# Every third batch of a routed-expert combine summed by TensorE and ScalarE in place of GpSimd

## The chip, the cores and the metric

The kernel runs on one core of one Trainium2 chip. The metric is the device time of one execution in microseconds, as the median of several runs. PE is TensorE, DVE VectorE, ACT ScalarE, Pool GpSimd and SP SyncE. The engines run side by side, each through its own list of instructions, and meet only at semaphores.

## What is computed

Sixteen sequences of 128 tokens with 256 channels go through a gated cross-attention and a gated transformer layer with grouped-query attention and 32 routed experts, 4 of them per token. The part that matters is the end of the last layer:

```python
hmid = jax.nn.silu(g) * u * cw[:, :, None]
moe_y = jnp.einsum('tei,eih->th', hmid, wed).reshape(B, S, H)
shared = jax.nn.silu(xn @ wsg) * (xn @ wsu) @ wsd
return resid2 + moe_y + shared
...
x = x + jnp.tanh(g_ffn[0]) * _L0_ffn_ref(...)
```

For each token the outputs of its four experts, already weighed, are added up and added to the rest of the sum, in float32.

## The kernel before

The kernel has three stages. The first two, cross-attention and self-attention with routing, leave `x1`, a tile of 128 tokens x 16 batches x 256 channels in SBUF, which holds everything but the experts' part; the shared expert is added to it on DVE early in the third (`add_shared`, semaphore `b_shared`, which counts to 16).

The third stage runs over 96 tiles of 128 routed rows. PE computes a tile with its expert's weights, ACT scales the result into `y_out`, and Pool scatters its 256-channel rows by an indirect DMA to `y_rows` in DRAM (line 1591), where the four rows of one token stand side by side. PE is through with this at about 937 us and Pool at about 940 us.

Then comes the combine, the last stage, in which the diff lies. When the last scatters have landed, SP issues sixteen loads (line 1153), one per batch, in order; each brings 128 tokens x 4 rows x 256 channels, 512 KB, into the batch's slot of `got` (the profile calls its memory `gu`) and raises the batch's semaphore `s_g[b]`. All sixteen slots are there at once, so no load waits for a sum. Summing a batch takes three dependent additions: halves of the four rows (512 wide, DVE line 1541 or Pool line 1604), the two that are left (256 wide, 1544 or 1607), and the result onto `x1` (256 wide, 1547 or 1610), where each waits for the one before by a semaphore. Before, batches 1, 4, 7, 10 and 13 were summed by Pool (`by_pool`), the other eleven by DVE, both in rising order. ACT's queue issues the sixteen stores of `x1` to the output, 128 KB each, strictly in the order of the batches (line 1399): ahead of each it waits for `b_comb` (DVE's batches) or `b_comb_p` (Pool's). At the end ACT waits until all stores have landed.

The order of the work is written out by hand; there is no planner. PE has its own tile of PSUM, eight banks of 128 x 512 float32 called `banks`, all free once the tiles are through. `ident` is the 128 x 128 identity, a part of the table `tab`.

Of the kernel before, what the change touches and what calls it, by code (L numbers as in the profile page):

```python
# [23 lines left out]
ALU = mybir.AluOpType  # L24
# [4 lines left out]
NB, S, H = 16, 128, 256  # L29
# [7 lines left out]
E, TOPK, I = 32, 4, 128  # L37
# [66 lines left out]
def later(b, n=1):  # L104

    return not isinstance(b, int) or b >= n


def build(nc, x, ctx_in, g_xattn, g_ffn, gamma, ln1_w, ln2_w, wq, wk, wv, wo, gate_wt, bias_e,
# [9 lines left out]
    with ExitStack() as stack:  # L119
        def sb(name, shape, dt=F32):  # L120
            return stack.enter_context(nc.sbuf_tensor(name, shape, dt))

        def bank(name, n=1):
            return stack.enter_context(nc.psum_tensor(name, [P, n, 512], F32))

        def sem(name):
            return stack.enter_context(nc.semaphore(name))
# [4 lines left out]
        ident = col["ident"]  # L132
# [9 lines left out]
        x1 = sb("x1", [P, NB, H])  # L142
# [13 lines left out]
        banks = bank("banks", 8)  # L156
# [8 lines left out]
        with ExitStack() as px:  # L165
# [65 lines left out]
            @block.sync  # L231
            def _(sp):
                sp.dma_start(x1[:, 0:QB, :], x[0:QB].rearrange("b s h -> s b h")).then_inc(s_x[0], 16)
                for i in range(1, 4):
                    sp.dma_start(x1[:, QB * i:QB * (i + 1), :],
                                 x[QB * i:QB * (i + 1)].rearrange("b s h -> s b h")).then_inc(s_x[i], 16)

                for b in range(NB):
                    store_parts(sp, b, b % RING)
                    if 1 <= b < NB - RING + 1:  # L240
                        sp.wait_ge(xs["k_split"], 4 * b)
                        sp.dma_start(ctx_sb[:, (b + 3) % RING], ctx_in[b + 3]).then_inc(s_ctx[(b + 3) % RING], 16)
                    load_stacks(sp, b, b % RING)
                    if b == 0:
                        sp.wait_ge(xs["blank"], 2)
                        sp.dma_start(x_rows[EMPTY_ROW:EMPTY_ROW + P], blank[:]).then_inc(s_blank0, 16)
                    for e in range(E // NB * b, E // NB * (b + 1)):
                        sp.dma_start(x_rows[e * REGION:e * REGION + BLANK].rearrange("(c p) h -> p c h", p=P),
                                     blank[:].unsqueeze(1).to_broadcast([P, BLANK // P, ROW])).then_inc(s_blank0, 16)
                sp.dma_start(gate_sb[:], gate_wt).then_inc(s_w, 16)  # L250
                for w_sb, w in ((wk_sb, wk), (wv_sb, wv), (wq_sb, wq)):
                    sp.dma_start(w_sb[:], w.rearrange("(t p) n -> p t n", p=P)).then_inc(s_w, 16)
# [371 lines left out]
        with ExitStack() as pf:  # L624
# [443 lines left out]
            def dve_shared_mul(dve, m):  # L1068
# [25 lines left out]
            got = gu[:].rearrange("p e t n -> p (e t n)")[:, 0:NB * TOPK * H].rearrange("p (b n) -> p b n", b=NB)  # L1094

            bs = {n: sem("b_" + n) for n in (
                "plan", "count", "tab", "tabp", "xtp", "xt", "gu", "silu", "hid", "htp",
                "ht", "y", "yo", "base", "sum", "comb", "sum_p", "comb_p", "planp", "held", "shared")}
            s_xl = [sem(f"s_xl{i}") for i in range(NX)]
            s_ys = [sem(f"s_ys{i}") for i in range(4)]  # L1100
            s_g = [sem(f"s_g{i}") for i in range(NB)]
# [2 lines left out]
            x_b, gu_b, h_b, y_b = (banks[:, 0], banks[:, 1]), (banks[:, 2], banks[:, 3]), (banks[:, 4], banks[:, 5]), \  # L1104
                (banks[:, 6], banks[:, 7])

            def by_pool(b):
                return b % 3 == 1 and b < NB - 1

            dve_batches = [b for b in range(NB) if not by_pool(b)]  # L1110
            pool_batches = [b for b in range(NB) if by_pool(b)]

            def in_loop(s):
                return not isinstance(s, int)
# [42 lines left out]
            def _(pe):  # L1157
# [124 lines left out]
                def down(s, j):  # L1282

                    if in_loop(s) or 2 <= s < TILES + 2:
                        pe.wait_ge(bs["hid"], s - 1)
                        if in_loop(s) or s >= 4:
                            pe.wait_ge(bs["ht"], s - 3)
                        nc.tensor.transpose(h_b[j % 2][:, 0:P], hid[:, j % 2], ident).then_inc(bs["htp"], 1)
                    if in_loop(s) or 3 <= s:
                        pe.wait_ge(bs["ht"], s - 2)  # L1290
                        if in_loop(s) or s >= 5:
                            pe.wait_ge(bs["yo"], s - 4)
                        e = expert_of(s - 3)
                        nc.tensor.matmul(y_b[(j - 1) % 2][:, 0:H], hid_t[:, (j - 1) % 2],
                                         dn[:, bass.ds(e, 1), :].rearrange("p a n -> p (a n)"), start=True, stop=True
                                         ).then_inc(bs["y"], 1)

                for s in range(TILES + SKEW):
# [2 lines left out]
                    up(s, s % NX)  # L1301
                    down(s, s % NX)

            @block.scalar
            def _(act):
                def body(b, u, prep=True, route=True, head=True):
# [85 lines left out]
                    step(s, s % 8)  # L1392

                for b in range(NB):
                    if by_pool(b):
                        act.wait_ge(bs["comb_p"], pool_batches.index(b) + 1)
                    else:
                        act.wait_ge(bs["comb"], dve_batches.index(b) + 1)
                    act.dma_start(out[b], x1[:, b, :]).then_inc(s_o, 16)
# [149 lines left out]
            @block.gpsimd  # L1549
            def _(pool):  # L1550
                def body(b, u, prep=True, route=True, head=True):
                    if route:
                        pool_rms(pool, b - 1)
                    blanks = later(b, 2)
                    if prep:
                        for r in range(5):
                            pool_rotate(pool, b + 1, 1 - u, r)
                            if blanks and r < TOPK:
                                pool_blank(pool, b - 2, u, r)
                    else:  # L1560
                        for k in range(TOPK):
                            pool_blank(pool, b - 2, u, k)
                    if route:
                        pool_copies(pool, b - 1, 1 - u)
                        pool_scatter(pool, b - 1, 1 - u)

                nc.gpsimd.memset(tick_p[:], 0.0).then_inc(fs["pool_init"], 1)
                pool.wait_ge(fs["pool_init"], 1)
                for r in range(5):
                    pool_rotate(pool, 0, 0, r)  # L1570
                body(0, 0, route=False)
                body(1, 1)
                body(2, 0)
                with pool.Fori(0, (NB - 6) // 2) as i:
                    body(2 * i + 3, 1)
                    body(2 * i + 4, 0)
                body(NB - 3, 1)
                body(NB - 2, 0, head=False)
                body(NB - 1, 1, prep=False, head=False)
                pool_rms(pool, NB - 1)  # L1580
                pool_copies(pool, NB - 1, 1)
                for k in range(TOPK):
                    pool_blank(pool, NB - 2, 0, k)
                pool_scatter(pool, NB - 1, 1)

                def put(s, j, i):
                    pool.wait_ge(bs["yo"], s + 1)
                    if in_loop(s) or s:
                        pool.wait_ge(bs["held"], s)
                    hold_p(3 + 2 * TOPK + i % 2).then_inc(bs["held"], 1)  # L1590
                    nc.gpsimd.indirect_dma_start(  # L1591
                        out=y_rows, out_offset=bass.IndirectOffsetOnAxis(ap=xt_int[:, j, H:H + 1].bitcast(U32), axis=0),
                        in_=y_out[:, i], in_offset=None, bounds_check=Y_ROWS - 1, oob_is_err=False).then_inc(s_ys[i], 16)

                for s in range(NX):
                    put(s, s % NX, s % 4)
                with pool.Fori(0, TILES // NX - 1) as n:
                    for j in range(NX):
                        put(NX * n + NX + j, j, j % 4)

                pool.wait_ge(bs["shared"], NB)
                for n, b in enumerate(pool_batches):
                    pool.wait_ge(s_g[b], 16)
                    nc.gpsimd.tensor_tensor(got[:, b, 0:2 * H], got[:, b, 0:2 * H], got[:, b, 2 * H:4 * H], ALU.add
                                            ).then_inc(bs["sum_p"], 1)
                    pool.wait_ge(bs["sum_p"], 2 * n + 1)
                    nc.gpsimd.tensor_tensor(got[:, b, 0:H], got[:, b, 0:H], got[:, b, H:2 * H], ALU.add
                                            ).then_inc(bs["sum_p"], 1)
                    pool.wait_ge(bs["sum_p"], 2 * n + 2)
                    nc.gpsimd.tensor_tensor(x1[:, b, :], x1[:, b, :], got[:, b, 0:H], ALU.add).then_inc(bs["comb_p"], 1)  # L1610


# [32 lines left out]
```

## Time and profile before

| what | value |
|---|---|
| median of 3 runs | 979.86 us (979.03 to 980.05) |
| the profiled execution | 979.12 us |
| its span, first to last instruction | 977.3 us |
| busy over the span: PE, DVE, ACT, Pool | 851.9, 639.5, 448.0, 496.6 us |
| sixteen loads of the last stage | 512 KB each, issued 941.6 to 949.8 us |
| sixteen stores | 128 KB each, issued 946.9 to 971.5 us |

Times within the span count from its start. The busy shares over the whole span say little about the last stage, which is 36 us long: PE and ACT do no work in it, so a stage like this is read from its own stretch. Matmul durations overlap, since PE is pipelined, and one float32 matmul shows up as two records. A number in square brackets behind an operation is how long its engine had been idle before it and what ended that. The granted clock is a share of TensorE's full speed, 2.4 GHz; 0.50 is 1.2 GHz.

### The profile page before, as it was taken

How to read it: one execution, taken by the hardware profiler on the slowest of the kernel's cores; microseconds unless marked ns; L12 is line 12 of the kernel's file. 1: busy time of each engine (PE TensorE's matmuls, PEld its weight loads, DVE VectorE, ACT ScalarE, POOL GpSimd, SP SyncE). 2: the span in 40 equal slices, each digit the busy share in tenths (PEclk: the TensorE clock that was granted, in tenths of full speed). 3: DMA queues.
4: the chain of work that ended last, by engine and by line, in shares of the span. 5: the costliest groups of instructions: out<-in, count | busy, mean ns of one | idle time of the engine just before them, and what ended most of it. 6: DMA issues, size and time to landing. Idle time of an engine off the chain costs nothing.

```text
span 977.3 us, 19888 instructions
## 1 busy us (share of the span) xinstructions
PE 851.9 (87%) x5733; PEld 627.5 (64%) x5733; DVE 639.5 (65%) x1499; ACT 448.0 (46%) x1432; POOL 496.6 (51%) x679
## 2 busy tenths in 40 slices
PE   0699999996699999999999999999997899999930
PEld 0244444442588888888888888888775677777720
DVE  5477777774556788777788787788734353343337
ACT  1144433332065555566555566555573354555420
POOL 7444444410222555555555555665544366666654
PEclk9999999999889999999999999999999899999975
DMA  7766666660940111011111011111313744444446
GB/s 213 189 175 172 170 172 172 161 205 1 297 150 6 39 38 42 31 49 43 43 38 43 32 43 43 43 44 40 114 45 105 215 144 126 128 124 125 126 166 270
DMA packets 77834, 107.08 MB, mean 110 GB/s; under 512 B 11206, under 2 KB 60621, under 8 KB 77520
## 3 DMA queue, kind: packets, MB, share of 16 engines
q1 hardware_dynamic: 61248, 74.14, 27.0%
q0 software_dynamic: 10560, 24.80, 7.2%
q10 hardware_dynamic: 5968, 7.42, 2.4%
q8 instruction: 30, 0.49, 0.2%
q14 instruction: 28, 0.23, 0.1%
HBM read 62.73 MB, written 47.77 MB: 113 GB/s over the span
## 4 chain that ended last, share of the span: by engine, by line
PE 38%; DVE 12%; issue 10%; POOL 9%; DMA 3%; ACT 2%; POOLq 1%; DVEq 0%; SPq 0%; ACTq 0%
PE banks L719 11%; PE banks L760 11%; POOL y_rows L1591 6%; PE banks L733 5%; DVE r_sin L864 4%; PE banks L749 4%; PE banks L742 2%; POOL tick_p L616 2%; PE banks L1277 1%; ACT pn L825 1%; DVE r_cos L864 1%; DMA y_rows<-y_out,wkv_sb 1%; PE banks L730 1%; DMA wkv_sb<-x_rows 1%; DVE gu L1541 1%
## 5 line engine op out<-in xcount | busy, mean ns | idle before, releaser
L978 POOL TENSOR_TENSOR gu<-r_cos,r_sin 128x512 f32<-128x512 f32 x80 | 102.2, 1278 | 169.2 <-DVE r_sin L864 169.2
L719 PE MATMUL banks<-h_t,wq_sb 128*128 128x128 f32 x1024 | 127.6, 278 | 4.4 <-DVE r_sin L864 4.1
L719 PEld LDWEIGHTS banks<-h_t,wq_sb 128*128 128x128 f32 x1024 | 120.5, 192 | 16.8 <-DVE r_sin L864 9.2
L548 ACT ACTIVATE probs<-banks 128x1024 f32<-128x1024 f32 x64 | 65.5, 1023 | 136.7 <-PE banks L480 136.7
L326 DVE TENSOR_REDUCE negmax<-banks 128x2 f32<-128x512 f32 x128 | 84.6, 684 | 53.7 <-PE banks L445 52.0
L760 PE MATMUL banks<-wo_sb,gu 128*128 128x256 f32 x512 | 117.0, 381 | 0.0
L1591 POOL DMA_INDIRECT y_rows<-y_out,wkv_sb x96 | 95.9, 998 | 41.2 <-POOL tick_p L616 36.3
L864 DVE TENSOR_TENSOR r_sin<-banks,tab 64x512 f32<-64x512 f32 x160 | 110.1, 688 | 5.0
L1277 PE MATMUL banks<-gu,xt_t 128*128 x384 | 103.2, 392 | 0.1
L760 PEld LDWEIGHTS banks<-wo_sb,gu 128*128 128x128 f32 x512 | 94.7, 190 | 11.8 <-ACT gu L838 0.2
L816 ACT ACTIVATE pr<-banks,fnegmax 128x128 f32<-128x128 f32 x256 | 90.1, 368 | 18.5 <-DVE fnegmax L875 18.5
L825 ACT ACTIVATE pn<-pr,rsums 128x128 f32<-128x128 f32 x256 | 82.4, 404 | 22.2 <-DVE rsums L882 22.2
L864 DVE TENSOR_TENSOR r_cos<-banks,tab 128x512 f32<-128x512 f32 x80 | 54.9, 686 | 44.4 <-PE banks L719 37.4
L1520 DVE TENSOR_TENSOR hid<-banks,gate_act 128x128 f32<-128x128 f32 x96 | 28.0, 291 | 78.9 <-ACT gate_act L1369 77.4
L838 ACT COPY gu<-banks 128x512 f32<-128x512 f32 x64 | 37.5, 586 | 90.0 <-PE banks L749 89.8
L1003 POOL DMA_INDIRECT x_rows<-xn,islot x64 | 62.5, 976 | 24.3 <-issue 24.3
L733 PEld LDWEIGHTS banks<-gu 128*128 128x128 f32 x512 | 68.5, 195 | 7.5 <-issue 5.0
L1277 PEld LDWEIGHTS banks<-gu,xt_t 128*128 128x128 f32 x384 | 66.5, 193 | 9.9 <-issue 3.7
L616 POOL TENSOR_TENSOR tick_p<-tick_p 128x1 f32<-128x1 f32 x188 | 40.0, 213 | 64.3 <-ACT y_out L1381 31.7
L733 PE MATMUL banks<-gu 128*128 128x128 f32 x512 | 68.8, 278 | 0.0
L749 PE MATMUL banks<-p_t,v_sb 128*128 128x512 f32 x128 | 65.9, 597 | 0.1
L1369 ACT ACTIVATE gate_act<-banks 128x128 f32<-128x128 f32 x96 | 26.6, 277 | 84.3 <-PE banks L1277 84.3
(175 smaller groups left out, 1653.0 us busy)
## 6 DMA issues: line engine op xcount, KB each, us to landing
wkv_sb<-x_rows SPq DMA_DIRECT2D x96, 129.0 KB, 2.1
x_rows<-blank SPq DMA_DIRECT2D x32, 258.0 KB, 4.7
gu<-y_rows SPq DMA_DIRECT2D x16, 512.0 KB, 10.7
q_stack<-q_dram SPq DMA_DIRECT2D x32, 192.0 KB, 3.7
k_stack<-k_dram SPq DMA_DIRECT2D x32, 192.0 KB, 4.1
dn<-in_wed SPq DMA_DIRECT2D x1, 4096.0 KB, 23.9
k_dram<-k_parts SPq DMA_DIRECT2D x48, 64.0 KB
q_dram<-q_parts SPq DMA_DIRECT2D x48, 64.0 KB
```

Of the source, the lines that this page charges most:

```text
L326: nc.vector.tensor_reduce(negmax[:, :, h:h + 1].rearrange("p t a -> p (t a)"), sc_b[h % 2].rearrange("p (t l) -> p t l", t=2), AX.X, ALU.m ...
L548: nc.scalar.activation(probs[:, unit], t_b[unit % 2].rearrange("p j (t l) -> p j t l", t=2), ACT.Exp, scale=XD ** -0.5).then_inc(xs["exp"], 1)
L719: last = nc.tensor.matmul(pj_b[c % 2][:, j * S:(j + 1) * S], w[:, t, at:at + D], h_t[:, t], start=(t == 0), stop=(t == KT - 1))
L733: last = nc.tensor.matmul(s_b[g % 2][:, j * S:(j + 1) * S], q_t[:, u, g * GQ + j], k_t[:, u, g], start=False, stop=(j == GQ - 1))
L749: nc.tensor.matmul(o_b, v_sb[:, u, g * D:(g + 1) * D], p_t[:].rearrange("p h s -> p (h s)"), start=True, stop=True).then_inc(fs["otp"], 1)
L760: last = nc.tensor.matmul(m_b[:, 0:H], o_t[:, h], wo_sb[:, h], start=(h == 0), stop=(h == HQ - 1))
L816: nc.scalar.activation(pr[:, g % 2, j], s_b[g % 2][:, j * S:(j + 1) * S], ACT.Exp, bias=negmax[:, g % 2, j:j + 1], accum_out=sums[:, g % 2 ...
L825: nc.scalar.activation(pn[:, j], pr[:, g % 2, j], ACT.Copy, scale=rsums[:, j:j + 1]).then_inc(fs["norm"], 1)
L864: nc.vector.tensor_tensor(dst[to:to + n].rearrange("p (h s) -> p h s", h=GQ), bank[at:at + n].rearrange("p (h s) -> p h s", h=GQ), col[tab ...
L978: nc.gpsimd.tensor_tensor(dst.rearrange("p h s -> p (h s)"), r_cos[:], r_sin[:], ALU.add).then_inc(fs["rope"], 1)
L1277: last = nc.tensor.matmul(gu_b[(j - 1) % 2][:, 0:2 * I], xt_t[:, (j - 1) % 2, t], gu[:, bass.ds(e, 1), t, :].rearrange("p a n -> p (a n)") ...
L1591: nc.gpsimd.indirect_dma_start(out=y_rows, out_offset=bass.IndirectOffsetOnAxis(ap=xt_int[:, j, H:H + 1].bitcast(U32), axis=0), in_=y_out[ ...
```

## The change

Batches 1, 4, 7, 10 and 13 are now summed by PE: for each, five matmuls with the identity as the stationary operand add the four expert rows and the batch's part of `x1` into one PSUM bank per batch (banks 0 to 4), and ACT copies the bank to `x1`, waits for its own copy and issues the batch's store. Pool has nothing left to do after its last scatter. DVE's eleven batches, the loads and the order of the stores are as they were.

```diff
@@ -1095,7 +1095,7 @@
 
             bs = {n: sem("b_" + n) for n in (
                 "plan", "count", "tab", "tabp", "xtp", "xt", "gu", "silu", "hid", "htp",
-                "ht", "y", "yo", "base", "sum", "comb", "sum_p", "comb_p", "planp", "held", "shared")}
+                "ht", "y", "yo", "base", "sum", "comb", "sum_pe", "comb_act", "planp", "held", "shared")}
             s_xl = [sem(f"s_xl{i}") for i in range(NX)]
             s_ys = [sem(f"s_ys{i}") for i in range(4)]
             s_g = [sem(f"s_g{i}") for i in range(NB)]
@@ -1104,11 +1104,11 @@
             x_b, gu_b, h_b, y_b = (banks[:, 0], banks[:, 1]), (banks[:, 2], banks[:, 3]), (banks[:, 4], banks[:, 5]), \
                 (banks[:, 6], banks[:, 7])
 
-            def by_pool(b):
+            def by_pe(b):
                 return b % 3 == 1 and b < NB - 1
 
-            dve_batches = [b for b in range(NB) if not by_pool(b)]
-            pool_batches = [b for b in range(NB) if by_pool(b)]
+            dve_batches = [b for b in range(NB) if not by_pe(b)]
+            pe_batches = [b for b in range(NB) if by_pe(b)]
 
             def in_loop(s):
                 return not isinstance(s, int)
@@ -1301,6 +1301,13 @@
                     up(s, s % NX)
                     down(s, s % NX)
 
+                pe.wait_ge(bs["shared"], NB)
+                for n, b in enumerate(pe_batches):
+                    pe.wait_ge(s_g[b], 16)
+                    for k in range(TOPK):
+                        nc.tensor.matmul(banks[:, n, 0:H], ident, got[:, b, k * H:(k + 1) * H], start=(k == 0), stop=False)
+                    nc.tensor.matmul(banks[:, n, 0:H], ident, x1[:, b, :], start=False, stop=True).then_inc(bs["sum_pe"], 1)
+
             @block.scalar
             def _(act):
                 def body(b, u, prep=True, route=True, head=True):
@@ -1392,8 +1399,11 @@
                     step(s, s % 8)
 
                 for b in range(NB):
-                    if by_pool(b):
-                        act.wait_ge(bs["comb_p"], pool_batches.index(b) + 1)
+                    if by_pe(b):
+                        n = pe_batches.index(b)
+                        act.wait_ge(bs["sum_pe"], n + 1)
+                        nc.scalar.copy(x1[:, b, :], banks[:, n, 0:H]).then_inc(bs["comb_act"], 1)
+                        act.wait_ge(bs["comb_act"], n + 1)
                     else:
                         act.wait_ge(bs["comb"], dve_batches.index(b) + 1)
                     act.dma_start(out[b], x1[:, b, :]).then_inc(s_o, 16)
@@ -1598,17 +1608,6 @@
                     for j in range(NX):
                         put(NX * n + NX + j, j, j % 4)
 
-                pool.wait_ge(bs["shared"], NB)
-                for n, b in enumerate(pool_batches):
-                    pool.wait_ge(s_g[b], 16)
-                    nc.gpsimd.tensor_tensor(got[:, b, 0:2 * H], got[:, b, 0:2 * H], got[:, b, 2 * H:4 * H], ALU.add
-                                            ).then_inc(bs["sum_p"], 1)
-                    pool.wait_ge(bs["sum_p"], 2 * n + 1)
-                    nc.gpsimd.tensor_tensor(got[:, b, 0:H], got[:, b, 0:H], got[:, b, H:2 * H], ALU.add
-                                            ).then_inc(bs["sum_p"], 1)
-                    pool.wait_ge(bs["sum_p"], 2 * n + 2)
-                    nc.gpsimd.tensor_tensor(x1[:, b, :], x1[:, b, :], got[:, b, 0:H], ALU.add).then_inc(bs["comb_p"], 1)
-
 
 def kernel(x, ctx_2048, g_xattn, g_ffn, L0_xattn_gamma, L0_ffn_ln1_w, L0_ffn_ln2_w, L0_ffn_wq, L0_ffn_wk, L0_ffn_wv,
            L0_ffn_wo, L0_ffn_gate_w, L0_ffn_bias_e, L0_ffn_weg, L0_ffn_weu, L0_ffn_wed, L0_ffn_wsg, L0_ffn_wsu,
```

How the instructions stand on ACT at the end of the program: the first five stores before the change. `out_x` is the output, and the semaphore in brackets is the one that the row waits for (`b_comb` from DVE, `b_comb_p` from Pool).

```order
L1399 DMA out_x<-x1 128x256 [waits b_comb]
L1399 DMA out_x<-x1 128x256 [waits b_comb_p]
L1399 DMA out_x<-x1 128x256 [waits b_comb] x2
L1399 DMA out_x<-x1 128x256 [waits b_comb_p]
```

The same place after the change, with `b_sum_pe` from PE and `b_comb_act` from ACT itself:

```order
L1409 DMA out_x<-x1 128x256 [waits b_comb]
L1405 COPY x1<-banks 128x256 [waits b_sum_pe]
L1409 DMA out_x<-x1 128x256 [waits b_comb_act]
L1409 DMA out_x<-x1 128x256 [waits b_comb] x2
L1405 COPY x1<-banks 128x256 [waits b_sum_pe]
L1409 DMA out_x<-x1 128x256 [waits b_comb_act]
```

A copy now stands ahead of the store of each of the five batches, in the queue that also issues every other store.

PE at its end, after against before: `gu` is the batch's slot of `got`, `tab` the identity, and `s_g1` is raised by the load of batch 1.

```order
 L1294 MATMUL banks<-dn,hid_t 128x256
+L1308 MATMUL banks<-gu,tab 128x256 [waits s_g1,b_shared]
+L1308 MATMUL banks<-gu,tab 128x256 x3
+L1309 MATMUL banks<-x1,tab 128x256
+L1308 MATMUL banks<-gu,tab 128x256 [waits s_g4]
+L1308 MATMUL banks<-gu,tab 128x256 x3
+L1309 MATMUL banks<-x1,tab 128x256
```

Three more groups like these follow, for batches 7, 10 and 13. They stand behind all of PE's other work, and each waits for one load.

## Rows read from the trace of the kernel before

**Rows 1.** Busy time in three stretches of the last stage; columns in the first line

```profile
core 0: us, PE busy (x) PEld busy (x) DVE busy (x) ACT busy (x) POOL busy (x), PEclk, DMA share, GB/s
950.00:955.00 5.00, 0.00 (x0) 0.00 (x0) 4.86 (x7) 0.00 (x0) 3.20 (x3) 0.50 1.03 406
965.00:967.80 2.80, 0.00 (x0) 0.00 (x0) 2.73 (x4) 0.00 (x0) 2.64 (x3) 0.50 1.00 377
967.80:971.50 3.70, 0.00 (x0) 0.00 (x0) 3.53 (x7) 0.00 (x0) 0.34 (x1) 0.50 0.33 113
```

**Rows 2.** Chain that ended last, 940 to 978 us, shares by line

```profile
by line: DVE gu L1541 25.0%; DVE gu L1544 19.6%; DVE x L1547 16.5%; DMA gu<-y_rows 14.0%; DMA y_rows<-y_out,wkv_sb 5.6%; SPq L1153 2.0%; issue 1.7%; SPq L1151 0.1%
```

**Rows 3.** Work in order of time, last stage: start us, us, engine, line, operation

```profile
946.61 1.39 POOL L1604 TENSOR_TENSOR gu<-gu 128x512 f32<-128x512 f32 x1 [6.22 <-DMA gu<-y_rows]
...
955.12 1.80 POOL L1604 TENSOR_TENSOR gu<-gu 128x512 f32<-128x512 f32 x1 [1.39 <-DMA gu<-y_rows]
955.83 1.37 DVE L1544 TENSOR_TENSOR gu<-gu 128x256 f32<-128x256 f32 x1
956.99 0.79 POOL L1607 TENSOR_TENSOR gu<-gu 128x256 f32<-128x256 f32 x1
957.23 0.83 DVE L1547 TENSOR_TENSOR x<-x,gu 128x256 f32<-128x256 f32 x1
...
964.72 1.43 POOL L1604 TENSOR_TENSOR gu<-gu 128x512 f32<-128x512 f32 x1 [1.49 <-DMA gu<-y_rows]
...
969.86 0.68 DVE L1541 TENSOR_TENSOR gu<-gu 128x512 f32<-128x512 f32 x1
970.58 0.42 DVE L1544 TENSOR_TENSOR gu<-gu 128x256 f32<-128x256 f32 x1
971.04 0.42 DVE L1547 TENSOR_TENSOR x<-x,gu 128x256 f32<-128x256 f32 x1
971.50 0.34 ACTq L1399 DMA_DIRECT2D out_x<-x  x1
```

**Rows 4.** Groups by line, DVE, 940 to 978 us: busy us, mean ns | idle before

```profile
L1541 DVE TENSOR_TENSOR gu<-gu 128x512 f32<-128x512 f32 x11 | 10.8, 981 | 11.1 <-DMA gu<-y_rows 11.1
L1544 DVE TENSOR_TENSOR gu<-gu 128x256 f32<-128x256 f32 x11 | 7.8, 706 | 0.4
...
L1547 DVE TENSOR_TENSOR x<-x,gu 128x256 f32<-128x256 f32 x11 | 6.7, 608 | 0.4
```

**Rows 5.** Loads of the last two batches: issue duration, starts, time to landing

```profile
L1153 SPq DMA_DIRECT2D gu<-y_rows x2: 1101/1192/1283, 948.5 to 949.8; - x2
...
DMA to landing us min/median/max: 17.7/17.9/18.0
```

**Rows 6.** DMA queues, 937 to 978 us: packets, MB, share of 16 engines

```profile
q1 hardware_dynamic: 2304, 8.39, 52.1%
q10 hardware_dynamic: 2304, 2.10, 14.8%
```

**Rows 7.** Stores issued from 968 us on: issue duration, starts

```profile
L1399 ACTq DMA_DIRECT2D out_x<-x x4: 338/338/444, 968.5 to 971.5; - x4
```

**Rows 8.** Order of time, PE: full clock (748.76), half clock (761.70)

```profile
748.76 2.86 PE L1049 MATMUL banks<-dn,r_sin 128*128 128x256 f32 x12 [0.32 <-DVE r_sin L1072]
...
761.70 1.91 PE L1277 MATMUL banks<-gu,xt_t 128*128 x4
```

**Rows 9.** ACT's copies from PSUM, line 1059: duration ns min/median/max

```profile
L1059 ACT ACTIVATE r_cos<-banks x8: 376/383/403, 725.5 to 748.8; 128x256 f32<-128x256 f32 x8
```

**Rows 10.** Stretches around PE's clock changes; columns as in rows 1

```profile
708.00:710.00 2.00, 0.47 (x4) 0.47 (x5) 0.74 (x3) 1.80 (x8) 1.67 (x3) 1.00 0.33 118
710.00:712.00 2.00, 2.00 (x13) 1.79 (x11) 0.69 (x3) 2.00 (x10) 1.80 (x4) 0.65 0.19 70
760.00:762.00 2.00, 1.29 (x5) 0.90 (x6) 0.49 (x2) 0.00 (x0) 0.00 (x0) 0.50 1.07 308
764.00:766.00 2.00, 2.00 (x10) 1.61 (x9) 0.68 (x3) 0.41 (x2) 0.00 (x0) 0.69 1.08 308
941.00:943.00 2.00, 0.00 (x0) 0.00 (x0) 0.00 (x0) 0.00 (x0) 0.00 (x0) 0.50 0.36 33
```

## The prediction, made before the changed kernel ran

> **What bounds the kernel now.** I read the time by stretches first, then the chain of waits, then single rows of the last stage, because the diff touches nothing ahead of it. In the last stage sixteen loads (SP's queue) bring each batch's four expert rows per token into `got`, DVE or Pool sums them onto `x1`, and ACT's queue stores the batch. What the reader is to see in the stretches [rows 1]: until about 967.8 us the DMA engines are full (share 1.00 and above, some 400 GB/s) and DVE is full too (4.86 of 5.00 us); from 967.8 to 971.5 the DMA share is only 0.33 while DVE is still 3.53 of 3.70 us busy. So the loads set the pace, and at the end it is DVE that is late. The chain that ended last says the same [rows 2]: over the last 38 us its largest shares are the three DVE lines, 25.0, 19.6 and 16.5%, and the loads have 14.0%.
>
> Why DVE is late is in the single rows [rows 3]. With Pool idle one batch is 0.68, 0.42 and 0.42 us (969.86 to 971.46, 1.60 us with the gaps between dependent steps; the store is issued at 971.50). With Pool in its own sums the same DVE operations take 1.37 us (a 256-wide add started at 955.83, while Pool's 512-wide add ran from 955.12 to 956.92) and 0.83 us (957.23, beside Pool's next one). The means over the eleven DVE batches are 981, 706 and 608 ns [rows 4], against 0.68, 0.42 and 0.42 alone. DVE thus spends 10.8 + 7.8 + 6.7 = 25.3 us for what would take 11 x 1.52 = 16.7 us: 8.6 us are lost to Pool's operations.
>
> **The loads' own end.** The last load was issued at 949.8 and landed 18.0 us later, at 967.8; the one before, 948.5 + 17.7 = 966.2 [rows 5]. Batch 13, the last of the moved batches, landed just before Pool took it at 964.72 [rows 3]. Between batch 7 (955.12) and batch 13 six loads landed in 9.60 us, 1.60 us each. DVE alone needs 1.60 us for a batch at most, and has only 11 of every 16, so without the slow-down it waits for loads instead of the reverse.
>
> **The change part by part.**
>
> Removed: Pool's fifteen additions, and with them the slow-down of DVE. DVE's code and order stay. Batch 14, landed at 966.2, is then done by about 967.8, just as batch 15 lands. Its sums start 0.05 us later, take 1.60, and the store goes out 0.04 us after: 967.8 + 1.69 = 969.5, against 971.50. That is 2.0 us, the most this part can give, since the loads are not shortened by anything here. Not the 8.6 us of DVE: 6.6 of these become waiting for loads.
>
> Given back: stores now come earlier, and before the last load has landed they share the DMA engines with it. Sixteen stores took 14.8% of the 41 us between 937 and 978, so 0.38 us of all engines each; a load 52.1% of 41 over 16 = 1.34 us [rows 6]. Before, the stores of batches 12 to 15 were all issued at 968.5 or later [rows 7], after the last load. Afterwards batch 12 (landed at about 963.1) is stored before 965, and one store more competes with the loads: 0 us if the loads keep their lead, 0.76 if two stores get fully ahead. I take one, 0.35 us. Last load 968.15, last store issued at 969.85.
>
> Added on PE: five groups of five 128x256 f32 matmuls with the identity as the stationary side, after everything PE has. Six such matmuls took 2.86 us at 2.4 GHz (twelve records, two per matmul [rows 8]), so a group is 5/6 x 2.86 = 2.4 us. At 1.2 GHz two took 1.91 us with their drain [rows 8]. The upper end for a group is 2.5 x 1.91 = 4.8 us, which counts the drain two and a half times. The lower end takes one drain d and a spacing s of records that doubles at half clock: 11 s + d = 2.86 and 3 x 2 s + d = 1.91 give s = 0.19, d = 0.77, and for ten records 9 x 0.38 + 0.77 = 4.2 us. I take 4.6, since s by the full-clock row alone (2.86 / 12 = 0.24) is nearer the upper end. PE's clock is at half when the first group starts: it is 0.50 at 941 to 943, where PE has had nothing to do since 937 [rows 10]. Nothing else is queued on PE, so nobody waits behind its new waits but ACT.
>
> Added on ACT: five copies of 128x256 from PSUM, 0.38 us each by the same shape [rows 9], each followed by a wait of ACT for its own copy, about 0.05 us. Behind them in ACT's queue stand the stores of the next two batches, which can't leave before the PE batch. That is the one new coupling at the end: stores of 14 and 15 stand behind PE's batch 13. With batch 13 at 964.72 + 0.35 and PE at 2.4 us, PE is done at 967.5, the copy at 968.0, stores of 13 and 14 go by 968.5, and the store of 15 finds its queue free at 969.85, with 1.3 us to spare. So PE and ACT cost nothing as long as a group takes under about 3.7 us. Cover that hides them: DVE's work on 14 and 15.
>
> The number of instructions of the earlier 940 us is the same on every engine, the semaphores only change names; I take 0 for it.
>
> **The sum.** The profiled execution took 979.12 us, its span 977.3, and the last store was issued at 971.50, 5.8 us before the span's end; that tail stays. Change: 969.85 - 971.50 = -1.65 us. Against the median of 979.86 this gives 978.2 (the profiled execution would be 977.5). What a measurement of this kernel can tell from no change is about 0.2%, here 1.96 us, so this gain lies just inside it. Bounds of this case: 977.7 (nothing given back, with a few tenths of scatter) to 978.7 (two stores ahead).
>
> **The clock, row against rule.** PE works here in bursts between landings. The rows show both sides [rows 10]: with PE 1.29 of 2.00 us busy at 760 to 762 the clock was still 0.50, and it rose at 764 to 766 (0.69 in the mean), with PE busy for all 2.00 us; and where PE had 0.47 us of work between 708 and 710 it fell within 710 to 712 although PE was then busy. In the new stage the first group alone (4.2 us or more at half clock, next landing 3.8 to 4.8 us later) keeps PE nearly always busy, so I expect the clock to rise in the first or second group, and perhaps to fall again between the 2.4 us bursts. The Trainium skill, page TensorE: Matmul & The Clock Gate, section HAM oscillation — how this bites in real kernels, describes just such a kernel, with matmul bursts shorter than the waits for the next load, in which the array is back at the half clock for every burst. By that rule all five groups run at 1.2 GHz and the sum is that of the first rival below, 979.3 in place of 978.2.
>
> **Rivals.**
>
> PE at half clock throughout. Groups of 4.6 us starting at 946.6 (Pool's first start, [rows 3]) run back to back at first, since batch 4 lands under 4 us later: the fifth ends at 946.65 + 5 x 4.6 = 969.65. Copy and waits 0.5, then three stores that start 0.34 us apart [rows 7]: the last is issued at 970.85, a gain of 0.65 us only: 979.2 to 979.3 us. With 4.2 it is 978.9 (then 964.72 + 0.35 + 4.2 decides), with 4.8 there is no gain left. For it: the clock's fall between bursts at 708 to 712. Against: while groups are slow PE is nearly always busy, which is what brought the clock up at 764, and one fast group late is enough. Chance 0.20.
>
> PE becomes the bound, slower than before. If a group takes longer than the landings' spacing, each group starts later than the last, and all stores queue behind. The place is PE's line from batch 1 to 13. From 5 T = 971.5 - 1.2 - 946.65 it eats the whole gain at T = 4.73 us, and from T = 5.13 it is slower by more than 0.2%. The price if the odd fifth matmul costs as much as a pair, 3 x 1.91 = 5.73 us: last group ends at 975.3, last store 976.5, 5.0 us later than now: 984.9 us. Chance 0.07. Against: all rows at half clock stand below 4.8 us a group.
>
> The change doesn't do what it says for DVE. If DVE's long operations came from the full DMA and not from Pool, they stay and the end stays at 971.5: 979.9 us. For it: both fill the same 20 us. Against: 955.83 is long by just the time that Pool's operation still had to run. Chance 0.06.
>
> **How the numbers follow.** Forecast 0.67 at 978.2, with 0.28 of it under 977.9 (the loads keep their lead, or some scatter helps) and 0.39 above; half clock 0.20 at 979.3, no effect on DVE 0.06 at 979.9, PE bound 0.07 at 981.8 and more. Faster by over 0.2%: 0.29; within 0.2%: 0.38 + 0.20 + 0.06 = 0.64; slower: 0.07. A range of 977.5 to 979.6 holds the forecast and most of the half-clock case, 0.85 with little lost at both ends, so about 8 in 10.
>
> **What would show it.** DVE's three lines at 0.68, 0.42 and 0.42 us in all eleven batches, with idle time released by the loads: right on the slow-down. The last load landing at 968.0 to 968.3: right on the given-back part. The last chain ending through load 15 and DVE, and not through PE and ACT: right on the cover. PE groups of 2.4 us at the end, ACT's copies near 0.38 us. Wrong it would be if the last DVE sum ended before 969.5, if the three last stores left together right behind a PE copy, or if PE's groups began later than their loads landed.

## The result and the profile after

The changed kernel takes 974.9 us (median of 5 runs, 972.35 to 975.5), the kernel before 979.38 us (5 runs, 978.79 to 980.05): ratio 0.9946, 95% interval 0.9934 to 0.9957. In a second measurement it was 975.7 us (4 runs) against 981.9 us (21 runs), ratio 0.9944 (0.9924 to 0.9964). The two medians of the first measurement lie 4.5 us apart; the ratio is worked out from the single runs, and 0.54% of 979.4 us is 5.3 us. So the change brings some 5.3 us, where 1.65 us had been forecast.

Since the first 940 us differ from one trace to the next (the changed kernel's first load of the last stage came at 940.0 us in one and at 942.8 in another), everything below is counted from that first load. It is issued at 941.59 in the trace of before and at 940.03 in the one after.

| from the first load's issue, us | before | after |
|---|---|---|
| last load has landed | 26.3 | 26.6 |
| last store issued | 29.9 | 28.3 |
| last store has landed | 31.6 | 30.0 |
| end of the span | 35.7 | 30.4 |

Most of the gain lies between the third row and the fourth: the 4.1 us from the last store's landing to the end are now 0.4 us.

The stretches after the change, as in [rows 1]: the DMA engines are full until 966.7, and the last row shows that no compute engine works between the last store's issue and the end.

```profile
945.00:950.00 5.00, 4.90 (x12) 3.96 (x13) 3.38 (x7) 0.26 (x1) 0.00 (x0) 0.50 1.02 403
950.00:955.00 5.00, 4.42 (x19) 3.53 (x18) 3.03 (x7) 0.48 (x2) 0.00 (x0) 0.93 1.03 413
955.00:960.00 5.00, 2.24 (x6) 1.53 (x6) 3.30 (x7) 0.37 (x1) 0.00 (x0) 0.75 1.04 410
960.00:965.00 5.00, 4.88 (x13) 3.43 (x12) 2.81 (x6) 0.37 (x1) 0.00 (x0) 0.56 1.04 404
965.00:966.70 1.70, 1.05 (x5) 0.57 (x4) 1.52 (x3) 0.37 (x1) 0.00 (x0) 1.00 0.97 340
966.70:968.40 1.70, 0.00 (x0) 0.00 (x0) 1.55 (x4) 0.00 (x0) 0.00 (x0) 1.00 0.52 178
968.40:970.50 2.10, 0.00 (x0) 0.00 (x0) 0.00 (x0) 0.00 (x0) 0.00 (x0) 1.00 0.18 64
```

The same DVE groups as in [rows 4]: all three at the durations that they have alone, 17.0 us in sum against 25.3, and 17.3 us of waiting for loads where there were 11.1.

```profile
L1551 DVE TENSOR_TENSOR gu<-gu 128x512 f32<-128x512 f32 x11 | 7.6, 691 | 17.3 <-DMA gu<-y_rows 17.3
L1554 DVE TENSOR_TENSOR gu<-gu 128x256 f32<-128x256 f32 x11 | 4.7, 425 | 0.4
L1557 DVE TENSOR_TENSOR x<-x,gu 128x256 f32<-128x256 f32 x11 | 4.7, 425 | 0.4
```

The last load, answering to [rows 5]: issued at 948.3, landed 18.4 us later, at 966.7.

```profile
L1153 SPq DMA_DIRECT2D gu<-y_rows x2: 1077/1284/1492, 946.8 to 948.3; - x2
...
DMA to landing us min/median/max: 18.3/18.3/18.4
```

PE's groups, ACT's copies and the end in order of time. The start of each row is in us from the span's start, then its length. PE's five groups ran 945.10 to 949.70, 949.50 to 952.42, 953.00 to 955.42, 958.18 to 962.82 and 962.94 to 966.05; the copy of the last one is over at 966.46, the store of batch 13 goes at 966.49, that of 14 at 966.9, and batch 15's DVE sum, which ends at 968.31, is the last thing that anything waits for.

```profile
945.10 3.75 PE L1308 MATMUL banks<-gu,tab 128*128 128x256 f32 x8 [10.02 <-DMA gu<-y_rows]
...
948.64 1.06 PE L1309 MATMUL banks<-x,tab 128*128 128x256 f32 x2
...
953.00 1.99 PE L1308 MATMUL banks<-gu,tab 128*128 128x256 f32 x8 [0.58 <-DMA gu<-y_rows]
...
954.83 0.59 PE L1309 MATMUL banks<-x,tab 128*128 128x256 f32 x2
...
958.18 3.78 PE L1308 MATMUL banks<-gu,tab 128*128 128x256 f32 x8 [2.76 <-DMA gu<-y_rows]
...
961.76 1.06 PE L1309 MATMUL banks<-x,tab 128*128 128x256 f32 x2
...
962.94 2.68 PE L1308 MATMUL banks<-gu,tab 128*128 128x256 f32 x8
...
966.09 0.37 ACT L1405 COPY x<-banks 128x256 f32<-128x256 f32 x1 [2.86 <-PE banks L1309]
...
966.49 2.19 ACTq L1409 DMA_DIRECT2D out_x<-x  x3
...
967.89 0.42 DVE L1557 TENSOR_TENSOR x<-x,gu 128x256 f32<-128x256 f32 x1
```

What ended the span before is in a view that the prediction does not use: the source view of line 624, where every engine's program ends. There each engine has a DRAIN and then meets the others at a barrier of semaphores. Its columns are engine queue, operation, count, duration in ns min/median/max, first and last start. Before, with Pool's last addition (order of time) and the landing of the last store (source view of line 1399) below it:

```profile
L624 POOLq EVENT_SEMAPHORE  x2: 17/17/17, 977.1 to 977.2; - x2
...
L624 POOLq DRAIN  x1: 9731/9731/9731, 967.3 to 967.3; - x1
L624 DVEq DRAIN  x1: 464/464/464, 971.1 to 971.1; - x1
L624 ACTq COMPARE_BRANCH  x1: 38/38/38, 973.2 to 973.2; - x1
L624 ACTq DRAIN  x1: 8/8/8, 973.4 to 973.4; - x1
...
967.36 0.78 POOL L1610 TENSOR_TENSOR x<-x,gu 128x256 f32<-128x256 f32 x1
...
DMA to landing us min/median/max: 1.7/1.7/1.7
```

Pool's drain began at 967.3, while its last addition was still to run (to 968.14), and took 9731 ns: to 977.05, 8.9 us after that addition. Only then come the barrier's semaphores, 977.1 to 977.2, and the span's end at 977.3. ACT, which had waited for all stores, was through at 973.4. After the change:

```profile
L624 POOLq EVENT_SEMAPHORE  x2: 17/17/17, 970.3 to 970.4; - x2
L624 POOLq DRAIN  x1: 10676/10676/10676, 937.1 to 937.1; - x1
...
L624 DVEq DRAIN  x1: 464/464/464, 967.9 to 967.9; - x1
L624 ACTq COMPARE_BRANCH  x1: 38/38/38, 970.1 to 970.1; - x1
L624 ACTq DRAIN  x1: 8/8/8, 970.3 to 970.3; - x1
```

Pool's drain is even longer, 10676 ns, but it begins at 937.1 and is over at 947.7, under the loads. ACT's own drain at 970.3 is now the last one.

### The profile page after: what moved, and what is told of

Same layout as the page of the kernel before. It is cut to its first block, busy times and chain, and to the rows that moved or that the text cites. A ratio compares the mean times of both kernels' runs of the same rounds, so it can differ in the third digit from the quotient of the medians.

```text
span 970.5 us, 19978 instructions
## 1 busy us (share of the span) xinstructions
PE 868.5 (89%) x5783; PEld 640.2 (66%) x5783; DVE 633.5 (65%) x1499; ACT 450.1 (46%) x1437; POOL 480.3 (49%) x664
## 4 chain that ended last, share of the span: by engine, by line
PE 40%; issue 10%; POOL 9%; DVE 9%; DMA 4%; ACT 2%; SPq 1%; POOLq 1%; DVEq 0%; ACTq 0%
PE banks L719 12%; PE banks L760 11%; POOL y_rows L1601 6%; PE banks L733 5%; PE banks L749 4%; DVE r_sin L864 4%; PE banks L742 2%; DMA gu<-y_rows 2%; POOL tick_p L616 2%; PE banks L1277 1%; DMA y_rows<-y_out,wkv_sb 1%; DVE r_cos L864 1%; PE banks L730 1%; ACT pn L825 1%; POOL x_rows L1003 1%
## 5 line engine op out<-in xcount | busy, mean ns | idle before, releaser
L1376 ACT ACTIVATE gate_act<-banks 128x128 f32<-128x128 f32 x96 | 26.6, 277 | 84.6 <-PE banks L1277 84.6
```

## The experiments

The theory after the result (theory 1) has two gains. First, Pool's drain at the end of the program takes some 8.9 us from the end of Pool's last instruction and used to end last; without work in the last stage Pool drains under the loads (5.78 - 2.13 = 3.65 us, the tail from the last store's issue to the end, before and after). Second, DVE, no longer slowed, ends 1.6 us earlier. The rivals: scatter of the first stages, relief of DVE alone, or a drain that depends on Pool's arithmetic. All ratios below are against the kernel before on the same chip; "end" is the span's end, and it and the last store's issue are counted from the first load's issue. All times are in us.

| kernel | ratio (95%) | Pool's last instruction to end of its drain | last store issued | end |
|---|---|---|---|---|
| before | 1 | 8.9 | 29.9 | 35.7 |
| after | 0.9946 (0.9934 to 0.9957) | 8.9 | 28.3 | 30.4 |
| changed kernel again | 0.9944 (0.9924 to 0.9964) | 8.9 | 28.2 | 30.3 |
| one late Pool operation | 0.9999 (0.998 to 1.0019) | 8.9 | 28.2 | 35.7 |
| one late Pool wait | a single run | 8.9 (from the wait's end) | 28.0 | 35.6 |
| before, early drain | 0.9969 (0.9952 to 0.9985) | 0.1 | 30.9 | 33.1 |
| before, batch 13 on DVE | 0.9965 (0.9953 to 0.9977) | 8.9 | 29.6 | 31.7 |
| Pool's sums beside, drained | 0.9984 (0.9971 to 0.9996) | 0.1 | 30.9 | 33.0 |
| all sixteen on DVE | 0.9941 (0.992 to 0.9962) | 8.9 | 28.3 | 30.4 |
| all on DVE, stores on SP | 0.9958 (0.9942 to 0.9975) | 8.9 | 28.2 | 30.4 |
| changed, stores on SP | 0.996 (0.9946 to 0.9973) | 8.9 | 28.6 | 30.8 |

**The changed kernel again.**

> The changed kernel once more, for its scatter and a second trace. Theory 1 (Pool's drain at the end of the program was what ended last before; it is hidden now): the time from the last store's issue to the end of the span is again about 2.1 us, against 5.8 us before, and the time 974.9 us, within 1.5. Theory 2 (the gain beyond the foreseen 1.65 us is scatter of the first stage, which began 1.3 us earlier in the profiled run): 977 to 978 us, and a tail of 2 us in this trace only by chance.

The tail was 2.1 us again (last store issued at 970.94, end at 973.1), the first load came at 942.79, and the ratio stayed. Theory 2 has fallen: the gain does not come from a first stage that happened to be short.

**One tiny operation of Pool at the end.** Added behind Pool's scatters in the changed kernel:

```diff
+                pool.wait_ge(s_g[NB - 1], 16)
+                nc.gpsimd.memset(tick_p[:, 0:1], 0.0).then_inc(bs["held"], 1)
```

> The changed kernel with one tiny operation on Pool (a one-column memset) that waits for the last load. Theory 1 (Pool's drain takes some 8.9 us from the end of Pool's last instruction, whatever that is): last load at about 966.7 of a 970.5 us span, so Pool is through at 975.8 and the time is 5.3 us longer than the changed kernel's, about 980.2 us. Theory 2 (relief of DVE from Pool plus scatter): one tiny operation costs nothing, 974.9 us. Theory 3 (the drain's length depends on the amount of Pool's preceding work, fifteen additions): the drain is short here, 975 to 976 us.

A memset of 0.09 us costs the whole gain: the end moved from 30.4 to 35.7 us, the ratio to 0.9999. DVE was as fast as in the changed kernel, and the last store was issued as early. Pool's drain and the memset:

```profile
L624 POOLq DRAIN  x1: 9029/9029/9029, 969.2 to 969.2; - x1
...
969.24 0.09 POOL L1612 MEMSET tick_p<- 128x1 f32 x1 [27.66 <-DMA gu<-y_rows]
```

969.22 + 9.03 = 978.25, which is 8.9 us after the memset's end at 969.33. Fifteen additions or one memset give the same 8.9 us, so theory 3 has fallen too.

**A bare wait of Pool** for the last load, without the memset.

> The changed kernel with a bare wait of Pool for the last load, and no operation behind it. If the drain's 8.9 us begin only when Pool's list has come to it: from the first load's issue to the span's end 35.6 us as with the one tiny operation (the changed kernel has 30.4). If it is an operation of Pool, and not its waiting, that brings the drain in late: 30.4 us.

```profile
L624 POOLq DRAIN  x1: 8882/8882/8882, 968.5 to 968.5; - x1
```

The end is at 35.6 us. The drain's time runs from when Pool's list comes to it, idle as Pool was before.

**The kernel before with an early drain.** One line behind the last scatter of the kernel before:

```diff
+                pool.drain()
```

> The kernel before with an explicit drain of Pool right behind its last scatter, where it is hidden by the loads. Theory 1a (every drain of Pool costs about 8.9 us anew): 979.4 us, the final drain is as long as before; the early drain ends at about 949, so Pool's first sum comes some 2 us later but it catches up. Theory 1b (the drain's length is owed to the scatters and is paid once): the final drain is under 1 us, the tail shrinks from 5.8 to 2.2 us, 975.8 us. Theory 2 (relief of DVE alone): 979.4 us.

The first row is the drain at the program's end, the second the one that was added:

```profile
L624 POOLq DRAIN  x1: 1158/1158/1158, 968.9 to 968.9; - x1
...
L1601 POOLq DRAIN  x1: 10676/10676/10676, 941.4 to 941.4; - x1
```

The final drain was over 0.08 us after Pool's last addition (970.02 to 970.10), and the end came 2.6 us earlier than before (33.1 against 35.7; ratio 0.9969) with Pool still doing its sums. That is theory 1b: the length is owed to the scatters and is paid once. It is not the whole 3.65 us. The early drain held Pool until 952.1, four of its five sums then ran back to back, and DVE's operations beside them took 26.2 us in sum in place of 25.3; DVE fell behind its loads, and its last store went at 30.9 in place of 29.9.

**Batch 13 on DVE** in the kernel before: `b % 3 == 1 and b < NB - 3` in `by_pool`.

> The kernel before with batch 13 summed by DVE instead of Pool, so that Pool's last addition ends at about 963.2 instead of 968.1 us. Theory 1: the drain ends at 972.1 and is hidden; DVE has one batch more but is not slowed after 963, so its last sum ends at about 971.3 and the span at 973.5, 3.8 us shorter: 975.6 us. Theory 2 (relief of DVE alone, tail of 5.8 us kept): 979.2 us.

```profile
L624 POOLq DRAIN  x1: 9734/9734/9734, 965.6 to 965.6; - x1
...
L624 ACTq DRAIN  x1: 8/8/8, 975.9 to 975.9; - x1
```

Pool's last addition ended at 966.39 and its drain at 975.30, behind the last store's issue at 973.97 but before ACT's own drain at 975.9. End at 31.7 us, 4.0 us less than before; 3.8 had been expected. The measured ratio, 0.9965, is 3.4 us. Moving one batch, with no new engine, gives two thirds of the gain by the ratios and three quarters by the traces.

**Pool's sums beside those of PE**, in the changed kernel, behind an early drain; Pool's fifteen additions write to a tile that nobody reads, and the output is made by the other engines:

```diff
+                pool.drain()
+                pool.wait_ge(bs["shared"], NB)
+                spare = wq_sb[:, 0]
+                for n, b in enumerate(pe_batches):
+                    pool.wait_ge(s_g[b], 16)
...
+                    nc.gpsimd.tensor_tensor(spare[:, 0:2 * H], got[:, b, 0:2 * H], got[:, b, 2 * H:4 * H], ALU.add
+                                            ).then_inc(bs["held"], 1)
...
```

> The changed kernel, and Pool again makes the same fifteen additions of the same sizes at the same times, but into a spare tile, behind an explicit drain right after its last scatter. The sums of PE and ACT are the ones used. This brings back the slowing of DVE without the long last drain. Theory 1 (two separate gains, 3.65 us of drain and 1.6 us of DVE): DVE's means again 0.9 to 1.0, 0.7 and 0.6 us, first load to last store 29.9 us, tail 2.1: first load to end 32.0, ratio 0.996. Theory 2 (DVE's slowing costs nothing once the drain is hidden): 30.4 us and 0.9945.

```profile
L1551 DVE TENSOR_TENSOR gu<-gu 128x512 f32<-128x512 f32 x11 | 10.2, 924 | 11.0 <-DMA gu<-y_rows 11.0
...
L1554 DVE TENSOR_TENSOR gu<-gu 128x256 f32<-128x256 f32 x11 | 8.9, 805 | 0.4
...
L1557 DVE TENSOR_TENSOR x<-x,gu 128x256 f32<-128x256 f32 x11 | 7.2, 659 | 0.4
```

DVE is slow again: 26.3 us in sum for the same eleven batches against 17.0. The last store is issued at 30.9 and the end is at 33.0, 2.6 us more than in the changed kernel. So the slowing has a price of its own; it is 1.6 us as the kernel before had it, and 2.6 us here and in the early-drain kernel, where Pool starts its sums late. The 32.0 of the expectation left that out. The ratio, 0.9984, is 1.6 us below the kernel before; the 2.7 us of the traces lie at the edge of its interval. That interval and the changed kernel's lie apart, so this price is clear of the scatter.

**All sixteen batches on DVE**, `return False` in `by_pe`.

> All sixteen batches summed by DVE; nothing on Pool, PE or ACT in the last stage but the stores. Theory 1 (the whole gain is that Pool is out of the last stage: its drain hidden, DVE at full speed): DVE needs 16 x 1.52 = 24.3 us against some 24 us of landings, so it ends 1.65 us after the last load as in the changed kernel: ratio 0.994 to 0.995, first load to last store 28.2 to 28.5 us, tail 2.1. Theory 2 (PE and ACT have to take a third of the sums for the gain): the last store comes 3 us or more later, 0.998 or above.

```profile
L1551 DVE TENSOR_TENSOR gu<-gu 128x512 f32<-128x512 f32 x16 | 11.0, 686 | 10.1 <-DMA gu<-y_rows 10.1
L1554 DVE TENSOR_TENSOR gu<-gu 128x256 f32<-128x256 f32 x16 | 6.8, 425 | 0.6
L1557 DVE TENSOR_TENSOR x<-x,gu 128x256 f32<-128x256 f32 x16 | 6.8, 424 | 0.6
```

DVE has 24.6 us of work, with gaps of a few hundredths only, and still ends 1.6 us after the last load's landing, as in the changed kernel: last store at 28.3, end at 30.4, ratio 0.9941. PE and ACT are not needed for any of the gain. What the change did for the time was to take the sums from Pool; to whom it gave them made no difference here. It is as fast as the changed kernel within the intervals, with fewer instructions, and of all versions tried none is better.

**Stores of batches 10 to 14 on SP's queue**, first with all sums on DVE, then with the changed kernel's five on PE (there SP waits for ACT's copy):

```diff
+                for b in range(10, NB - 1):
+                    sp.wait_ge(bs["comb"], b + 1)
+                    sp.dma_start(out[b], x1[:, b, :]).then_inc(s_o, 16)
```

> All sixteen batches on DVE, and the stores of batches 10 to 14 issued on SP's queue, behind the loads, store 15 alone on ACT's. Stores that no longer share the DMA engines with the loads bring the last load forward: three stores at 0.38 us, so about 1.1 us; DVE's last batch and the tail follow: first load to end 29.3 us in place of 30.4, ratio 0.993 to 0.9935. If the five stores after the last load take longer than DVE's 1.65 us and the tail together, the tail grows and the time is that of all sixteen on DVE, 0.9945.

> The changed kernel (five batches on PE and ACT) with the stores of batches 10 to 14 issued on SP's queue behind the loads, store 15 on ACT's. With all sixteen on DVE these stores brought nothing, since DVE was busy without a gap; here DVE has eleven batches and waits for loads. If stores ahead of the last load are what delays it: last load about 1 us earlier, first load to end 29.4 us against 30.4 in the changed kernel, ratio 0.9935. If the loads' own rate sets it: 30.4 us, 0.9945.

Nothing was gained. With all on DVE the last batches stand back to back; the last load landed at 972.7, just when DVE was through with batch 14, and the end stays at 30.4:

```profile
972.70 0.69 DVE L1554 TENSOR_TENSOR gu<-gu 128x512 f32<-128x512 f32 x1
...
974.34 0.34 ACTq L1412 DMA_DIRECT2D out_x<-x  x1
```

With PE's help DVE waits for loads, and the last load landed 18.6 us after its issue, at 972.1, which is 26.9 us after the first one's issue (26.4 to 26.7 in the six traces of the changed kernel, two as it is and four with something added on Pool). But the edit did not take the stores out of the last load's way. The rows give packets, MB and share of the engines from the first load's issue to the last load's landing; q10 is ACT's queue and q1 SP's. The first is the kernel before, the second the changed kernel, the third the kernel before with the early drain, and the last two are this run, with a row of its stretches behind them:

```profile
q10 hardware_dynamic: 1698, 1.55, 17.0%
...
q10 hardware_dynamic: 1823, 1.66, 17.9%
...
q10 hardware_dynamic: 1435, 1.31, 14.8%
...
q1 hardware_dynamic: 2696, 8.75, 82.6%
q10 hardware_dynamic: 1436, 1.31, 14.0%
...
965.00:970.00 5.00, 4.36 (x14) 3.07 (x14) 3.05 (x6) 0.37 (x1) 0.00 (x0) 0.73 1.03 404
```

The loads are 8.39 MB, so 0.36 MB of the stores on SP's queue had moved before the last load had landed; with ACT's 1.31 that is 1.67 MB, as much as in the changed kernel. So this run does not test whether stores ahead of the last load delay it by 0.38 us each. The other traces lean that way without settling it: the last load landed at 25.4 us with 1.31 MB of stores moved by then (early drain), at 26.3 with 1.55 (before) and at 26.6 with 1.66 (after), but at 26.7 with 1.55 in the run with Pool's sums beside.

**What the drain's length follows.** Two single runs of the changed kernel with one more `pool.drain()`: between the self-attention stage and the 96 scatters, and after 48 of the 96 (the loop over `put` cut in two).

> The changed kernel with an explicit drain of Pool between the self-attention stage (126 indirect DMAs of Pool) and the 96 scatters of the expert stage. If the drain's length grows with the number of indirect DMAs since the one before: about 5 us for the early drain, and 3.9 us for the last one after Pool's last scatter, in place of 8.9. If it is the same whenever there were any: 8.9 us both times. The time is then that of the changed kernel or a few us longer, since the early drain may hold up the first scatter.

The first row is the drain at the end, the second the added one:

```profile
L624 POOLq DRAIN  x1: 9682/9682/9682, 940.3 to 940.3; - x1
...
L1605 POOLq DRAIN  x1: 6086/6086/6086, 745.5 to 745.5; - x1
```

The last scatter ended at 942.10, the drain at 950.00: 7.9 us for 96 scatters. The early one ended 2.5 us after the last scatter of its stage (749.08), for 124 indirect DMAs: the trace shows 64 and 60 of the two kinds, and not the 126 of the expectation. Neither of the two expectations came true: the length depends on what was issued since the last drain, but not in one proportion for both stages.

> The changed kernel with an explicit drain of Pool in the middle of its 96 scatters of the expert stage, so that 48 are left for the last drain. With a drain between the self-attention stage and the 96 scatters the last one took 7.9 us from the end of the last scatter. If the length grows with the scatters since the drain before: about 4 us here. If it is 8 us whenever there are some tens of them: 7.9 us again.

The drain at the end, and the last scatter:

```profile
L624 POOLq DRAIN  x1: 5768/5768/5768, 944.5 to 944.5; - x1
...
945.25 1.00 POOL L1601 DMA_INDIRECT y_rows<-y_out,wkv_sb  x1 [0.16 <-issue]
```

944.5 + 5.77 = 950.25 is 4.0 us after the last scatter's end (946.25). 48 scatters of the expert stage leave 4.0 us and 96 leave 7.9 us: 0.08 us each. The drain in the middle, with 124 + 48 indirect DMAs before it, ended 5.6 us after its last scatter and held Pool with PE's tiles behind it; the first load of the last stage came at 947.5 us, and the run took 979.7.

## Why the prediction was wrong, point by point

**DVE is slowed by Pool: right.** 0.69, 0.42 and 0.42 us in all eleven batches after; with Pool's additions brought back beside the same work they were 0.92, 0.80 and 0.66 us again.

**The last load stays, and 0.35 us are given back: about right in size, its reason not settled.** It landed 26.6 us after the first one's issue against 26.3, and between 26.4 and 26.7 in the six traces of the changed kernel with and without additions on Pool, so 0.1 to 0.4 us were given back. By then 1.66 MB of stores had moved in place of 1.55, which is nearly the one store more that the prediction took. That this is what delayed the load is not shown.

**Last store 1.65 us earlier: right.** 29.9 to 28.3, 1.6 us. By itself it would have brought nothing: with the store as early and Pool's drain late, as in the run with one tiny operation, the ratio is 0.9999.

**PE and ACT are hidden: right.** A group at half clock took 4.6 us, as taken, and one at full clock 2.4. The granted clock rose in the second group, fell in the wait before the fourth and rose in the fifth (0.50 at 945 to 950, 0.93, 0.75, 0.56 and 1.00 in the rows above). PE was through with batch 13 at 966.05, 1.8 us before DVE's last addition began, so the clock decided nothing. The Trainium skill, page TensorE: Matmul & The Clock Gate, section HAM oscillation — how this bites in real kernels, tells of a kernel whose matmul bursts are shorter than its waits for the next load and which starts every burst at the half clock. This trace agrees for the fourth group, after a wait of 2.8 us, and not for the third, after 0.6 us; its groups of 2.4 to 4.6 us are mostly longer than the waits between them, which is not the page's case.

**"That tail stays": this is the step that failed.** The 5.8 us between the last store's issue and the span's end were carried over whole, as if they belonged to the store. Of these 1.7 us were the store, 0.4 ACT's end and the barrier, and the rest, 3.65 us, was the wait for Pool's drain: 968.14 + 8.9 = 977.05. The sum asked who was late among the engines that work, and DVE was; but the program ends with the last engine that is through with its drain, and that was Pool. The chain of waits [rows 2] did not name it either, since it was followed back from the last working instruction, with the drain outside it. Its shares show the hole, though: they add up to 84.5% of the stretch from 940 us to the end, and the 15.5% that are missing, of 37.3 us, are the 5.8 us that the prediction carried over. The kernel before was thus not bound by DVE at all. Corrected, the sum is -1.6 - 3.65 = -5.25 us, against 5.3 us between the two traces when counted from the first load (35.7 to 30.4) and 5.3 us by the ratio.

**The rivals.** None of them named the drain, and the chance of 0.29 for faster by over 0.2% was meant for a few tenths more than the forecast, not for this. The change did its stated work, PE never became the bound, and half clock throughout did not come about.

## What to carry to other kernels

Ask of the last microseconds who lets the program end: look at the drains and the barrier at the end of the block, engine by engine, and split the time from the last store to the end into its parts before carrying it over. An engine that has issued many indirect DMAs should have its last instruction early, with other work left to hide its drain; here one batch given from Pool to DVE, or one explicit drain behind the scatters, brought by the traces half to three quarters of what the rewrite did. And when work is moved off an engine, try the simplest new place first: DVE alone was as good as PE and ACT.

## What the runs showed of the hardware that was not expected

- Pool's drain at the end took 8.9 us from the end of Pool's last instruction in every kernel without an explicit one, whether that was a scatter, an addition 28 us after the last scatter, a memset or a wait. Time that Pool spends idle does not shorten it. After an explicit drain the final one was over within 0.1 us of the last addition's end.
- It grows with the scatters since the last drain: 4.0 us for 48, 7.9 us for 96. The 124 indirect DMAs of the stage before left 2.5 us when drained on their own, but add only 1.6 us when 48 scatters follow them (5.6 against 4.0) and 1.0 us when 96 do (8.9 against 7.9). Why these earlier ones count for so little was not tried.
- A 256-wide addition of DVE took up to 1.37 us in place of 0.42 beside a 512-wide one of Pool on the same tile. Beside PE's matmuls that read this tile and ACT's copies it took 0.42, with the DMA engines full in both cases.
